# VectorE's pieces of one batch moved into the pauses of the next batch's layer norms

**Trace summary.** How to read it: one execution, slowest core, us unless ns; L and a number is a source line. 1 busy time by engine, 2 the same in 40 slices (tenths; PEclk the granted TensorE clock), 3 DMA queues, 4 the chain that set the end, 5 groups by cost and what they waited for, 6 DMA issues and landing times. The chain is left out here.

```text
span 2912.1 us, 44043 instructions
## 1 busy us (share of the span) xinstructions
PE 2005.7 (69%) x10732; PEld 680.4 (23%) x10732; DVE 2075.6 (71%) x4301; ACT 1270.2 (44%) x1555; POOL 802.6 (28%) x992
## 2 busy tenths in 40 slices
PE   4479999998657888762226767676676578887622
PEld 2211222211222222242111111111123222222421
DVE  6647777788577878667258889898945777876671
ACT  5778999985432545400023333333223334554000
POOL 2200000000131323210225666666611313333102
PEclk8799999999777999855657677777688779998555
DMA  4332111210141111120300000000001411110203
GB/s 150 92 91 59 55 56 56 59 38 27 54 118 49 46 46 42 34 87 0 106 0 0 1 0 0 0 0 0 0 1 41 127 44 46 46 46 30 87 0 105
DMA packets 131987, 133.56 MB, mean 46 GB/s; under 512 B 18240, under 2 KB 120768, under 8 KB 131648
## 3 DMA queue, kind: packets, MB, share of 16 engines
q1 hardware_dynamic: 130624, 129.95, 15.4%
q0 software_dynamic: 1280, 2.62, 0.3%
HBM read 68.80 MB, written 57.02 MB: 43 GB/s over the span
## 5 line engine op out<-in xcount | busy, mean ns | idle before, releaser
L606 ACT ACTIVATE h_pr<-h_s 128x1024 f32<-128x1024 f32 x512 | 498.0, 1022 | 97.5 <-PE h_s L645 86.1
L945 ACT ACTIVATE layer_attn_pr<-layer_attn_s 128x1024 f32<-128x1024 f32 (+2 forms) x384 | 327.6, 881 | 341.3 <-PE layer_attn_s L995 340.9
L699 DVE TENSOR_REDUCE h_top<-h_m 128x1 f32<-128x512 f32 x512 | 333.3, 680 | 105.0 <-PE h_m L622 104.1
L2333 POOL TENSOR_TENSOR all_v<-ss_st,ss_c_sb 128x512 f32<-128x512 f32 x256 | 345.2, 1351 | 213.9 <-DVE ss_st L2270 212.5
L930 POOL TENSOR_SCALAR_AFFINE_SELECT layer_attn_pr<-layer_attn_pr 128x256 f32<-128x256 f32 (+1 forms) x384 | 185.5, 483 | 502.6 <-ACT layer_attn_pr L945 502.4
L1075 DVE CUSTOM_DVE_ANT_0 layer_attn_masked_m<-layer_attn_m,layer_attn_ramp 128x384 bf16<-128x384 f32 (+1 forms) x512 | 303.4, 614 | 20.1 <-PE layer_attn_m L967 13.0
L967 PE MATMUL layer_attn_m<-layer_attn_ks,layer_attn_qs 64*128 64x128 bf16 (+3 forms) x1024 | 283.2, 321 | 49.3 <-DVE layer_attn_top L1075 37.0
L2270 DVE TENSOR_TENSOR_SCAN ss_st<-ss_decay,ss_u 128x512 f32<-128x512 f32 x256 | 309.5, 1209 | 0.0
L658 PE MATMUL h_o<-h_pr,h_vq 128*32 128x512 f32 x2048 | 274.5, 608 | 0.5 <-ACT h_pr L606 0.5
L2038 PE MATMUL ss_u<-ss_stack,ss_spread 96*128 96x512 bf16 x256 | 117.4, 471 | 177.9 <-DVE ss_st L2270 177.8
L645 PE MATMUL h_s<-h_qs,h_ks 64*128 64x512 bf16 x1024 | 223.1, 386 | 6.9 <-ACT h_pr L606 5.6
(11 more groups left out here) (347 smaller groups left out, 3061.5 us busy)
## 6 DMA issues: line engine op xcount, KB each, us to landing
layer_attn_qs<-stack_q SPq DMA_DIRECT2D x128, 98.0 KB
h_ks<-stack_k SPq DMA_DIRECT2D x128, 96.0 KB
stack_q<-heads_layer_q_part SPq DMA_DIRECT2D x96, 128.0 KB, 2.3
stack_k<-heads_layer_k_part SPq DMA_DIRECT2D x96, 128.0 KB, 2.3
layer_attn_ks<-stack_k SPq DMA_DIRECT2D x128, 96.0 KB
expert_planes<-layer_experts_in_zeros SPq DMA_DIRECT2D x16, 512.0 KB, 2.9
h_qs<-stack_q SPq DMA_DIRECT2D x64, 98.0 KB
stack_q<-heads_h_q_part SPq DMA_DIRECT2D x48, 128.0 KB, 2.3
```

What stands on the lines that cost most here:

```text
L606: act.activation(pr[2 * (p % 2) + p2][:, :, :], s_ps[p2][:, :, :], ACT.Exp, scale=1.0)\
L699: dve.tensor_reduce(top[g % 2][:, j % 2, j // 2, qt:qt + 1], m_ps[(g + n) % 2][:, :], AX.X, ALU.max, negate=True).then_inc(m_read, 1)
L945: act.activation(pr_of(g, u)[:, :, 0:w], s_ps[u % 2][:, :, 0:w], ACT.Exp, scale=SCALE)\
L2333: pool.tensor_tensor(hc[j % HC], st[j % STATES][:, :], c_sb[f][:, :], ALU.mult)\
```

**Timings so far.**

| | before |
|---|---|
| median of 3 runs | 2912.74 us |
| profiled execution | 2913.81 us |
| its span | 2912.1 us |
| TensorE matmuls, busy | 2005.7 us (69%) |
| VectorE, busy | 2075.6 us (71%) |
| ScalarE, busy | 1270.2 us (44%) |
| GpSimd, busy | 802.6 us (28%) |
| mean granted clock of TensorE | 0.808 |

**Computes.**

```python
def _layernorm(x, axis=-1, eps=1e-05):
    m = jnp.mean(x, axis=axis, keepdims=True)
    v = jnp.var(x, axis=axis, keepdims=True)
    return (x - m) / jnp.sqrt(v + eps)
...
# Hopfield block, on x = _layernorm(x)
mu = jnp.mean(hidden_states, axis=-1, keepdims=True)
var = jnp.mean(jnp.square(hidden_states - mu), axis=-1, keepdims=True)
x = (hidden_states - mu) * jax.lax.rsqrt(var + EPS_LN) * ln_w + ln_b
q = (x @ Wq + bq).reshape(B, S, NH, HD)
k = (x @ Wk + bk).reshape(B, S, NH, HD)
v = (x @ Wv + bv).reshape(B, S, NH, HD)
q = _l2norm(q)
k = _l2norm(k)
...
# causal block, on x = _layernorm(x)
rms = jax.lax.rsqrt(jnp.mean(x * x, axis=-1, keepdims=True) + EPS)
return w * x * rms
...
q, k, v = jnp.split(x @ w_qkv, 3, axis=-1)
out_r = xr * c - xi * s_
out_i = xr * s_ + xi * c
...
x = x + _L0_attn_a_ref(_layernorm(x, axis=-1), ...)
x = x + _L0_ffn_ref(_layernorm(x, axis=-1), ...)
x = x + _L0_attn_b_ref(_layernorm(x, axis=-1), ...)
x = x + _L0_ffn_ref(_layernorm(x, axis=-1), ...)
```

**Modification.**

`layer_norm` gets a second callback, `squared`, called while ScalarE squares. In hp the lower bound on the sums of squares (`sums`) goes into the squaring of norm h, `values` from the inverse root of norm x to that of norm h, and `units` into the inverse root of norm x, ahead of its output. In both causal stages `turn` is cut into `stay_part`, `swap_part` and `turned`, which are spread over the four pauses, and the rests of q and k (`rests`) go into the inverse root of norm x, ahead of its output. The other engines' programs and the operations themselves are the same.

```diff
--- before.py
+++ after.py
@@ -111,7 +111,7 @@
                ("a_log", 1), ("g1", 1), ("g2", 1), ("b_ffn1", 4), ("b_ffn2", 1)])
 
 
-def layer_norm(dve, steps, pool_steps, b, tag, x, out, st, cen, sq, eps, centre=True, act_steps=None, between=None):
+def layer_norm(dve, steps, pool_steps, b, tag, x, out, st, cen, sq, eps, centre=True, act_steps=None, between=None, squared=None):
 
 
 
@@ -125,6 +125,8 @@
            .then_inc(*steps(f"{tag}_cen"))
         dve.wait_ge(steps.sem, steps.at(b, f"{tag}_cen"))
         src = cen
+    if squared:
+        squared()
     if act_steps:
         dve.wait_ge(act_steps.sem, act_steps.at(b, f"{tag}_sq"))
     else:
@@ -246,9 +248,9 @@
                 DN.lead(dve)
                 DV.lead(dve)
 
-                def norm_h(b, between=None):
+                def norm_h(b, between=None, squared=None):
                     layer_norm(dve, DN, PO, b, "h", x[:, bass.ds(b * NT, NT), :], h[:, bass.ds(b * NT, NT), :], st,
-                               cen[:, :, :], sq[:, :, :], EPS_LN, act_steps=AN, between=between)
+                               cen[:, :, :], sq[:, :, :], EPS_LN, act_steps=AN, between=between, squared=squared)
 
                 def norm_x(b, between=None):
                     dve.wait_ge(DN.sem, DN.at(b, "h_out"))
@@ -257,11 +259,13 @@
                     layer_norm(dve, DN, PO, b, "x", h[:, bass.ds(b * NT, NT), :], xn[:, :, :], st2, cen[:, :, :],
                                sq[:, :, :], EPS_LN, act_steps=AN, between=between)
 
-                def values(b):
+                def sums(b):
                     for n, name in enumerate("qk"):
 
                         dve.wait_ge(PE.sem, PE.at(b, f"{name}_ss"))
                         dve.tensor_scalar(inv[n][:, :], ss_ps[n][:, :], 1e-24, None, ALU.max).then_inc(*DV(f"{name}_ss"))
+
+                def values(b):
                     dve.wait_ge(PE.sem, PE.at(b, "v"))
                     dve.tensor_tensor(v[:, bass.ds(b * NT, NT), :], v_ps[:, :, :],
                                       PACK_A.of(wt, "bv").unsqueeze(1).to_broadcast([P, NT, D]), ALU.add)\
@@ -276,11 +280,12 @@
                 def project(b, more):
 
                     if more:
-                        norm_h(b + 1)
-                        norm_x(b + 1, lambda: values(b))
+                        norm_h(b + 1, lambda: values(b), lambda: sums(b))
+                        norm_x(b + 1, lambda: units(b))
                     else:
+                        sums(b)
                         values(b)
-                    units(b)
+                        units(b)
                     for n, name in enumerate("qk"):
                         dve.wait_ge(AC.sem, AC.at(b, f"{name}_p0"))
                         dve.wait_ge(PR.sem, PR.at(b - 1, f"{name}_rest2"))
@@ -1191,29 +1196,35 @@
                         dve.wait_ge(PW.sem, PW.at(b, "turn"))
                         dve.tensor_tensor(xb, xb, n_ps[:, :, :], ALU.add).then_inc(*DW("add"))
 
-                def norm_h(b, between=None):
+                def norm_h(b, between=None, squared=None):
                     if way_out:
                         dve.wait_ge(DW.sem, DW.at(b, "add"))
                         dve.nop(nofuse=True)
                     layer_norm(dve, DN, PO, b, "h", x[:, bass.ds(b * NT, NT), :], h[:, bass.ds(b * NT, NT), :], st,
-                               cen[:, :, :], sq[:, :, :], EPS_LN, act_steps=AN, between=between)
-
-                def norm_x(b, between=None):
+                               cen[:, :, :], sq[:, :, :], EPS_LN, act_steps=AN, between=between, squared=squared)
+
+                def norm_x(b, between=None, squared=None):
                     dve.wait_ge(DN.sem, DN.at(b, "h_out"))
                     dve.wait_ge(PE.sem, PE.at(b - 1, "xt"))
                     dve.nop(nofuse=True)
                     layer_norm(dve, DN, PO, b, "x", h[:, bass.ds(b * NT, NT), :], xn[:, :, :], st2, None, sq[:, :, :],
-                               EPS_RMS, centre=False, act_steps=AN, between=between)
-
-                def turn(b, n):
+                               EPS_RMS, centre=False, act_steps=AN, between=between, squared=squared)
+
+                def stay_part(b, n):
 
                     name = "qk"[n]
                     dve.wait_ge(PE.sem, PE.at(b, name))
                     dve.tensor_tensor(stay[n][:, :], stay_ps[n][:, :], PACK_F.of(wt, "cos"), ALU.mult)\
                        .then_inc(*DV(f"{name}_stay"))
+
+                def swap_part(b, n):
+                    name = "qk"[n]
                     dve.wait_ge(PE.sem, PE.at(b, f"{name}_sw"))
                     dve.tensor_tensor(swap[n][:, :], swap_ps[n][:, :], PACK_F.of(wt, "sin"), ALU.mult)\
                        .then_inc(*DV(f"{name}_swap"))
+
+                def turned(b, n):
+                    name = "qk"[n]
                     dve.wait_ge(DV.sem, DV.at(b, f"{name}_swap"))
                     dve.tensor_tensor(stay[n][:, :], stay[n][:, :], swap[n][:, :], ALU.add)\
                        .then_inc(*DV(f"{name}_turned"))
@@ -1222,11 +1233,16 @@
 
                     if more:
                         add(b + 1)
-                        norm_h(b + 1, lambda: turn(b, 0))
-                        norm_x(b + 1, lambda: turn(b, 1))
+                        norm_h(b + 1, lambda: (turned(b, 0), stay_part(b, 1)), lambda: (stay_part(b, 0), swap_part(b, 0)))
+                        norm_x(b + 1, lambda: rests(b), lambda: (swap_part(b, 1), turned(b, 1)))
                     else:
-                        turn(b, 0)
-                        turn(b, 1)
+                        for n in range(2):
+                            stay_part(b, n)
+                            swap_part(b, n)
+                            turned(b, n)
+                        rests(b)
+
+                def rests(b):
                     for n, name in enumerate("qk"):
                         dve.wait_ge(AC.sem, AC.at(b, f"{name}_p0"))
                         dve.wait_ge(PR.sem, PR.at(b - 1, f"{name}_rest2"))
```

**Predicted.** The prediction took the preparation stages to be paced by a ring through VectorE's norms, ScalarE's squares and copies, and TensorE's products of the batch before. Its sum was 2912.7 + 36 - 6 + 2 = 2945 us, range 2934 to 2953.

**Outcome.** Run time went up by 2.4%.

The changed kernel takes 2983.68 us (median of four runs, 2981.49 to 2984.99), against 2913.59 us before (four runs too): 1.0239 times as long, 95% interval [1.0222, 1.0257]. That is 70 us slower, where 32 us were forecast. The profiled execution took 2984.99 us, its span is 2983.1 us.

A forecast was written before the change was run, and what follows sets the result against it.

The forecast's parts named there:

- hp, 36 us lost: Hopfield preparation: VectorE stands in norm h's pause until TensorE's sums of squares end; seven passes at about 5.1 us lose 36 us.
- layer2, 6 us gained: layer2 preparation: pauses filled with nearly ready inputs; VectorE's pass 1.3 us shorter, next `xt` 0.9 us earlier, seven passes gain 6 us.
- layer4, 2 us lost: layer4 preparation: late swapped q moves norm h's reduction 2.1 us; shorter later pauses leave 0.3 a pass, 2 us lost.
- The way to the other side: hp: TensorE's sums ready near the pause, only 0.2 us lost a pass, layer2's gain decides, about 2910 us; no own chance.

**Why the prediction was wrong.**

The main cause of the 70 us is that VectorE, which keeps its order, came in norm h's pauses to pieces whose product TensorE had not made yet. With these pieces alone moved to other pauses, and all else of the change kept, the kernel took 2922.0 us instead of 2983.7: 61.7 of the 70.1 us were back. By the profiles, 38.0 of them lie in the Hopfield preparation (hp), where VectorE's waits account for them. In the two causal preparations (layer2 and layer4) the move gave 20.4 us; in layer2 it also ended an overlap of norm x's output with GpSimd, which holds a part of that share. The prediction had the direction and the largest term, but said 2945 us and at most 2953: it missed by 39 us, all in the two causal preparations and what follows the second.

- **hp, 36 us lost: right.** The step said that VectorE stands still until TensorE has the sums of squares of q and k, 5.1 us in each of seven passes, and that nothing gives this back. The stage grew from 115.2 to 152.0 us, 36.8. VectorE stood 33.1 us for the sums, 3.7 to 6.9 in a pass, and the squaring for norm x and the exponentials moved behind it. That this was the wait is shown by a run: with the bounds on the sums moved into the squaring of norm x and v's bias back into its inverse root, the stage took 114.0 us. The forecast did not see that a second piece was too early: with the bounds alone moved the stage still took 125.4 us, because VectorE then stood 15.6 us in the seven passes for v's product, which the bias is added to. In the changed kernel the longer wait ahead of it hides that one.

- **layer2, 6 us gained: the step that failed.** The stage lost 10.6 us. The step said that the pauses are filled with inputs that are nearly ready, that VectorE's pass gets 1.3 us shorter and that the next `xt`, behind the transposes, comes 0.9 us earlier. It took each piece's duration, and the time of TensorE's products against VectorE's, from the old trace. In the new order a pass took 15.53 us instead of 14.14: the swapped q was waited for 1.01 us; GpSimd's inverse root ran 1.52 us instead of 1.01, beside an addition of VectorE; and the output of norm x ran 1.58 us instead of 0.69, beside GpSimd's third of q (the last of its three bf16 parts), which the rests (q and k less their first part) now release just ahead of it. The transposes and the next `xt` hang on that output, so its length is paid in every pass, and a later `xt` makes the products of q later in the next pass: `xt` had started 0.09 us ahead of the addition that opens VectorE's pass, and now started 1.44 us behind it. So the inputs that were nearly ready in the old trace came later against VectorE. With GpSimd's third held back until the output was written, and nothing else changed, layer2 fell from 127.8 to 120.8 us. With q's three pieces in the inverse root of norm h as before and k's in the squaring of norm x, it took 114.7 us, less than the 117.2 before the change.

- **layer4, 2 us lost: the right wait, far too small.** The stage lost 17.9 us. The step said that the late swapped q moves norm h's reduction by 2.1 us, and that shorter pauses later give most of that back, so that 0.3 us a pass are left. In one pass of the trace the reduction came 6.68 us behind the pass's first sum (2331.72 to 2338.40) instead of 3.30 (2262.69 to 2265.99), 3.4 us later, and of that only 0.6 came back: the pass took 15.46 us instead of 12.63. The delay was larger because `xt` itself slid behind VectorE: before, it started 0.12 us behind that first sum (2262.81); after, 1.44 us behind it (2333.16), so that the plain q was waited for as well, 2.53 us in that pass and 21.7 us in the stage. Little came back because the output of norm x ran 1.58 us here too, and the inverse roots about 1.4. With the rests put back behind the output of norm x the stage lost 6.1 us of its growth, with the thirds held 4.7, with q's pieces moved 7.6. These are three cuts in one ring and needn't add up. What holds the last 10.3 us of this stage stays open: with q's pieces moved, the trace still shows, in its passes, waits of 0.25 to 0.80 us for the plain q and of 0.65 to 1.01 for the swapped q, and the output of norm x at 1.58 us, with the rests still ahead of it. No run put q's pieces and the rests back together.

- **Left out of the sum: layer4's attention, 6.0 us.** Nothing in it was changed. It took 361.4 and 361.5 us in the two profiled kernels whose causal preparations are those of the change, and 352.3 to 355.7 in the kernel before and in the four that have other causal preparations. In the view by windows (start and end, length, then busy us of TensorE, its weight loads, VectorE, ScalarE, GpSimd, granted clock, share and rate of the transfers), these are 40 us from 18 us behind the attention's start, before the change and after:

```profile
2351.00:2371.00 20.00, 16.08 (x82) 4.12 (x81) 11.00 (x34) 7.84 (x9) 3.48 (x8) 0.60 0.12 32
2371.00:2391.00 20.00, 17.05 (x140) 5.53 (x138) 16.03 (x49) 10.22 (x13) 6.44 (x15) 1.00 0.16 42
...
2416.00:2436.00 20.00, 16.26 (x69) 4.06 (x70) 10.56 (x31) 6.35 (x7) 3.14 (x7) 0.50 0.14 41
2436.00:2456.00 20.00, 17.95 (x119) 5.13 (x119) 13.11 (x37) 9.46 (x11) 4.76 (x11) 0.78 0.08 22
```

  After the change the granted clock is at its lower level of 1.2 GHz (0.50) for 20 us, and 0.78 in the next 20. The 20 us at 0.50 do not explain the length by themselves: with the rests put back behind the output of norm x, the clock stood at 0.50 there too and at 0.95 in the next 20 us, and the attention took 354.3 us. Over the whole attention the clock was 0.91 in the two long ones and 0.93 to 0.94 in the five others. So length and clock go together; that the clock is the cause, and why it came back later, no run here shows.

- **The way to the other side** that was named, TensorE's sums standing ready near the pause, about 2910 us, did not happen: they ended at 43.63 + 1.04 = 44.67, 4.7 us behind the end of the centring (39.96).

**What to carry to other kernels.**

Before a piece is put into a pause, set the end of its producer, in the pass where it will run, beside the start of the pause: a pause of 0.70 us is worth nothing to a piece whose input comes 4.7 us later, and an engine in fixed order passes that wait on to all behind it. Then look which engine the earlier piece sets free, and beside what its work will now run: here the rests released GpSimd exactly when VectorE wrote the output that TensorE waits for. A duration from the old trace holds only for the old neighbours. The old trace also had the price: in layer4 the centring of norm h, 0.69 us elsewhere, ran 1.60 us beside GpSimd's thirds.

**What was not expected of the hardware.**

VectorE and GpSimd slow each other, by kind of operand and by who starts first. The output of norm x (128x512 f32, two tensors from SBUF) took 0.69 us alone and 1.58 where it started just behind GpSimd's third of q. That third, first to start, kept the 1.15 us that it takes alone; the third of k, which started while the slowed output still ran, took 1.61. Where the output started 0.22 us ahead of the third of q instead, the output took 0.69 us and the third 1.49. GpSimd's inverse root of 128x4 took 1.01 us beside VectorE's products from PSUM, and 1.41 to 1.52 where an addition or subtraction of two tensors from SBUF had started on VectorE just ahead of it (1.01 again where it started ahead of one).

The starts and ends look like one waiting for the other: in layer2 the third of q ran from 841.19 to 842.34, and the output, started at 841.30, ended at 842.88, 0.54 us behind it; the third of k, started at 842.30, ended at 843.91, 1.03 us behind the output. The Trainium skill, page "SBUF — State Buffer", section "Who interferes with whom", says that VectorE and GpSimd share one pair of ports under an exclusive lock. These rows agree with it roughly: the one that starts second ends 0.54 us behind the first where it takes 0.69 us alone, and 1.03 us behind it where it takes 1.15.
